# Moving the output scale of an attention projection into its weight, and the product's copy to ScalarE

## The chip, the cores and the metric

The kernel runs on one core of one Trainium2 chip. The metric is the device time of one execution in microseconds (us), from the first to the last instruction and what little lies around them. Lower is better.

## The reference

One transformer block with adaptive layer norm: attention whose four linear layers use binary weights, then a mixture of experts. The input x is 1024 rows of 512 (fp32). Cut to what matters here:

```python
mod = (silu(c) @ wmod).reshape(1, 6, 1, 512)
sa, ca, ga, sb, cb, gb = mod[:, 0], mod[:, 1], ..., mod[:, 5]
ga = (2 * (ga >= 0) - 1) * maximum(abs(ga), 0.25)      # gb alike

def bitnet_linear(x, weight, scale_param):
    s = maximum(mean(abs(weight), axis=1), 1e-08)
    y = einsum('bsi,oi->bso', x, sign(weight / s[:, None]))
    y = y * (s * scale_param)[None, None, :]
    return nan_to_num(y, nan=0.0, posinf=1e6, neginf=-1e6)

h = layernorm(x) * (1 + ca) + sa
q, k, v = bitnet_linear(h, ...)        # 32 query heads, 8 key/value heads, 16 wide
out = softmax(q @ k.T / 4) @ v
x = x + ga * bitnet_linear(out, o_weight, o_scale)
h = layernorm(x) * (1 + cb) + sb       # layernorm adds 1e-5 to the variance
x = x + gb * (moe(h) + shared(h))      # 16 experts, top 2; a shared SwiGLU of 512
```

## The kernel before

The rows are held as 8 tiles of 128. Five engine queues are written out by hand and meet at semaphores; there is no scheduler. The stages are: layer norm and the q, k, v projections; attention in 8 groups (one for each key/value head), each in two halves of 512 query columns; the output projection with the second layer norm; the gate (router); 31 expert tiles; and the end, where expert results are gathered and added.

**Attention.** For each half of a group, VectorE takes row maxima of scores (L900), splits them into parts (L921 to L924), TensorE transposes them, VectorE copies them out (L932), and SyncE's `load_max` (L289) sends them by two small DMAs into two rows of `q_ring`. The exact scores of the half (`score`, L1308) contract with those rows, so TensorE waits for that DMA. ScalarE takes the exponentials (L706), and `pv` (L1322) multiplies by v. SyncE stores each half's result to memory and reads it back transposed with the sums; VectorE inverts the sums (L938); SyncE spreads them over partitions (`inv`, L325); GpSimd's `divide` (L552) multiplies. `copy_v` (L506) prepares v for a group two ahead.

**GpSimd before and during attention.** It splits the late query units (L482 to L494). Then it finishes `rows[:, 2, :]`, the output scale s times o_scale (L519, L520), and the two gate rows ga and gb (`keep_from_zero`, L470 to L474, twice). Then it clears `c_bc` (L525) and issues `zero_rows` (L556), DMAs that write zeros over the buffer `rows_d` in memory, where the experts' input rows are scattered later: one tile and then ten tiles at this point, ten more in each of two later rounds. After that come the divisions, `copy_v` and the loads of expert weights (L532).

**The output projection.** TensorE multiplies each of the 8 tiles of `oT` by `signw_o`, the signs of the weight, four fp32 matmuls a tile (L1141), into three PSUM banks in turn (`ps[:, t % 3, :]`). Tile t waits until the bank of tile t - 3 was read (`o_mm_read`). Tiles 4 to 7 also wait for the last division, which GpSimd makes between its second and third tile. VectorE's `norm_and_scale(t, u)` works on projection tile t and on the layer norm statistics of tile u = t - 2: scale the product from PSUM into `h2` (L974), statistics (L977), the mask of values that are not finite (L982), the clamp (L983), the mean and variance (L986), the replacement (L989), the add of epsilon (L993), the predicated copy (L996), then, after ScalarE's square root (L721), a reciprocal and a shift (L999, L1000). GpSimd multiplies by ga and adds the residual (L582, L584), which gives the x that the statistics of the tile need two steps later. ScalarE's `normalise` (L725) writes h2.

After four normalised tiles TensorE transposes them by chunks of columns (L1418). ScalarE's `modulate` (L733) copies two chunks after tile 3 and the other two after tile 4; then `shared_up(0)` and the gate's logits follow on TensorE (both L1141).

```python
for t in range(TT):
    deviation(t)
    normalise(t)
    if t in (TT // 2 - 1, TT // 2):
        modulate(0, (0, 1) if t < TT // 2 else (2, 3))
```

Of the kernel before, what the change touches and what calls it, by code (L numbers as in the profile page):

```python
# [4 lines left out]
P = 128  # L5
S = 1024
D = 512
KC = D // P
TT = S // P
# [23 lines left out]
LN_EPS = 1e-5  # L33
# [23 lines left out]
def build(nc, x, wqkv, wo, qk_scale, v_scale, o_scale, gate, wgu, wd, sgu, sd, c, wmod, out):  # L57
# [7 lines left out]
    with ctx:  # L65
        def sb(name, shape, dt=f32):
            return ctx.enter_context(nc.sbuf_tensor(name, shape, dt))

        def sem(name):
            return ctx.enter_context(nc.semaphore(name))  # L70
# [33 lines left out]
        heads = sb("heads", [P, P])  # L104

# [116 lines left out]
        z_scaled, x_added = sem("z_scaled"), sem("x_added")  # L222
        h2_ready, h2_t, h2T_ready, logits = sem("h2_ready"), sem("h2_t"), sem("h2T_ready"), sem("logits")
# [212 lines left out]
        def _(pool):  # L436
# [5 lines left out]
            pool.wait_ge(consts, 4)  # L442
# [14 lines left out]
            pool.wait_ge(consts, 12)  # L457
# [5 lines left out]
            def link(ins):  # L463

                linked[0] += 1
                ins.then_inc(pool_chain, 1)
                pool.wait_ge(pool_chain, linked[0])
# [52 lines left out]
            link(nc.gpsimd.tensor_tensor(rows[:, 2, :], rows[:, 2, :], o_mean, ALU.mult))  # L520
            pool.wait_ge(mod_read, 2)
# [98 lines left out]
        def _(act):  # L620
# [97 lines left out]

            def deviation(t):
                act.wait_ge(var_ready, 3 + t)  # L720
                nc.scalar.activation(rstd[:, t:t + 1], rstd[:, t:t + 1], ACT.Sqrt).then_inc(std_ready, 1)  # L721
# [19 lines left out]

            for t in range(TT):
                deviation(t)
                normalise(t)
                if t in (TT // 2 - 1, TT // 2):
                    modulate(0, (0, 1) if t < TT // 2 else (2, 3))
# [51 lines left out]
        def _(dve):  # L798
# [165 lines left out]
            def norm_and_scale(t, u):  # L964

                if t == 0:

                    dve.wait_ge(oT_ready, 2 * NKV - 1)
                if t == TT // 2:
                    dve.wait_ge(oT_ready, 2 * NKV)  # L970
                if t is not None:
                    v = h2[:, t, :]
                    dve.wait_ge(o_mm, t + 1)
                    V.tensor_tensor(v, ps[:, t % 3, :], rows[:, 2, :], ALU.mult).then_inc(o_mm_read, 1)  # L974
# [3 lines left out]
                if t is not None:  # L978
                    dve.wait_ge(o_mm_read, t + 1)
                    if t > 0:  # L980
                        dve.wait_ge(z_ready, t)
                    V.tensor_scalar(zm, v, 0.0, 0.0, ALU.mult, ALU.not_equal)  # L982
                    clamped = later(V.tensor_scalar(za, v, BIG, -BIG, ALU.min, ALU.max))  # L983
                if u is not None:
                    dve.wait_ge(dve_chain, stats_done)
                    mean_done = later(V.bn_aggr(mv[:, u, :], stats[:, u, :]))  # L986
                if t is not None:
                    dve.wait_ge(dve_chain, clamped)
                    replaced = later(V.scalar_tensor_tensor(out=za, in0=v, scalar=0.0, in1=za, op0=ALU.max,  # L989
                                                            op1=ALU.min))  # L990
                if u is not None:
                    dve.wait_ge(dve_chain, mean_done)
                    V.tensor_scalar(rstd[:, u:u + 1], mv[:, u, 1:2], LN_EPS, None, ALU.add).then_inc(var_ready, 1)  # L993
                if t is not None:
                    dve.wait_ge(dve_chain, replaced)
                    V.copy_predicated(v, zm, za).then_inc(z_ready, 1)  # L996
# [21 lines left out]
            dve.wait_ge(consts, 12)  # L1018
# [118 lines left out]
        def _(pe):  # L1137
# [25 lines left out]
            pe.wait_ge(consts, 12)  # L1163
# [233 lines left out]
            pe.wait_ge(sign_ready, 2)  # L1397
# [207 lines left out]
```

## Time and profile before

| what | value |
|---|---|
| time, three runs | 730.14 us median (729.75 to 732.99) |
| the profiled execution: its own time | 731.57 us |
| its span, first to last instruction | 730.0 us |
| TensorE busy | 656.9 us (90%) |
| VectorE busy | 496.1 us (68%) |
| ScalarE busy | 357.8 us (49%) |
| GpSimd busy | 196.0 us (27%) |
| granted TensorE clock, mean | 0.96 of full speed |

PE is TensorE's matmuls, PEld its weight loads, DVE is VectorE, ACT is ScalarE, POOL is GpSimd, SP is SyncE; SPq is SyncE's queue issuing a DMA. A time at the start of a row is in us from the span's start. "Busy" counts instructions that compute; an engine that waits inside an instruction is counted as busy. Attention runs from about 97 to 463 us, the output projection and second layer norm from 463 to 501 us, the gate and the shared experts' first part to about 570 us, the experts to about 691 us.

### The profile page before, as it was taken

To read this page: it belongs to the slowest core of one execution; us is meant where nothing else is said; L and a number is where in the kernel's file an instruction comes from. 1 tells how busy PE (TensorE), PEld (TensorE's weight loads), DVE (VectorE), ACT (ScalarE), POOL (GpSimd) and SP (SyncE) were. 2 spreads that over 40 slices of the span, in tenths; PEclk is the share of its full clock that TensorE was granted. 3 is DMA by queue.
4 is the path that set the end of the run, shared out by engine and by line. 5 is a ranking of instruction groups with operands and counts; after the bars stand their busy time and mean duration, and the time that the engine had idled before them with its cause. 6 is when DMAs were issued, how large, how long until landed. Compare 5 with 4: busy or idle time off the path is not lost.

```text
span 730.0 us, 11225 instructions
## 1 busy us (share of the span) xinstructions
PE 656.9 (90%) x3197; PEld 308.7 (42%) x3198; DVE 496.1 (68%) x982; ACT 357.8 (49%) x451; POOL 196.0 (27%) x200
## 2 busy tenths in 40 slices
PE   3898999998999999999999998996999999999992
PEld 2563443333333333333333332333754566666540
DVE  6786568997989989889899990397241344444254
ACT  2542157676767777677676778315300133333211
POOL 3009999991001010010100100264034000000074
PEclk9999679999999999999999999998699999999997
DMA  8762121225406232162324511243124144445273
GB/s 324 313 165 68 36 53 53 81 88 192 130 24 239 73 102 68 29 237 73 99 63 144 195 31 31 63 207 129 44 84 174 44 145 144 144 144 160 85 206 139
DMA packets 37755, 88.03 MB, mean 121 GB/s; under 512 B 9632, under 2 KB 10272, under 8 KB 35680
## 3 DMA queue, kind: packets, MB, share of 16 engines
q1 hardware_dynamic: 26352, 49.40, 21.7%
q0 software_dynamic: 6912, 30.15, 12.0%
q10 hardware_dynamic: 4464, 8.13, 3.0%
q8 instruction: 16, 0.26, 0.1%
q14 instruction: 11, 0.09, 0.0%
HBM read 55.28 MB, written 32.11 MB: 120 GB/s over the span
## 4 chain that ended last, share of the span: by engine, by line
PE 59%; DVE 21%; DMA 8%; issue 6%; POOL 2%; ACT 2%; SPq 1%; DVEq 0%; POOLq 0%; ACTq 0%
PE ps L1141 21%; PE ps L1281 14%; PE ps L1322 13%; DVE mxh L900 13%; PE ps L1493 4%; DMA rt<-o_d 2%; PE ps L1467 2%; POOL wgu_sb L608 2%; DMA sgu_sb<-in_wqkv 2%; PE ps L1308 1%; PE ps L1487 1%; DVE tmp L983 1%; DMA q_ring<-rt 1%; DMA o_d<-r 1%; PE ps L1147 1%
## 5 line engine op out<-in xcount | busy, mean ns | idle before, releaser
L900 DVE TENSOR_REDUCE mxh<-ps 128x1 f32<-128x512 f32 x512 | 319.5, 682 | 51.6 <-PE ps L1281 45.3
L706 ACT ACTIVATE rx<-ps 128x1024 f32<-128x1024 f32 x256 | 250.7, 1022 | 103.0 <-PE ps L1308 102.4
L1281 PE MATMUL ps<-k_ring,q_ring 48*128 48x512 f32 x512 | 193.2, 465 | 18.1 <-DVE mxh L900 11.0
L1281 PEld LDWEIGHTS ps<-k_ring,q_ring 48*128 48x128 f32 x512 | 83.6, 188 | 193.1 <-DVE mxh L900 167.7
L1308 PE MATMUL ps<-q_ring,k_ring 50*128 50x512 f32 x512 | 151.3, 438 | 3.1 <-DMA q_ring<-rt 1.7
L1322 PE MATMUL ps<-rx,r 128*32 128x512 f32 x1024 | 139.7, 618 | 0.8 <-ACT rx L706 0.7
L552 POOL TENSOR_TENSOR r<-r (+1 forms) x16 | 20.5, 1280 | 268.0 <-DMA r<-inv_d 267.9
L1308 PEld LDWEIGHTS ps<-q_ring,k_ring 50*128 50x128 f32 x512 | 71.8, 188 | 18.2 <-ACT rx L706 11.6
L1084 DVE TENSOR_SCALAR r<-ps,mcol 128x128 f32<-128x128 f32 x124 | 42.2, 403 | 31.3 <-PE ps L1467 31.3
L1141 PE MATMUL ps<-r,sgu_sb 128*128 128x512 f32 x128 | 59.2, 623 | 2.6 <-ACT r L733 2.6
L1141 PE MATMUL ps<-wgu_sb,r 128*128 x248 | 59.0, 381 | 1.5 <-issue 1.5
L1141 PE MATMUL ps<-r 128*128 128x512 f32 x128 | 55.9, 594 | 1.9 <-POOL r L552 1.9
L608 POOL DMA_INDIRECT wgu_sb<-moe_d,pos x16 | 15.4, 963 | 139.2 <-DMA moe_d<-r 134.7
L1141 PEld LDWEIGHTS ps<-wgu_sb,r 128*128 128x128 f32 x248 | 44.8, 190 | 7.6 <-issue 2.8
L1141 PEld LDWEIGHTS ps<-r,sgu_sb 128*128 128x128 f32 x128 | 25.4, 202 | 33.7 <-issue 30.6
L1141 PEld LDWEIGHTS ps<-r 128*128 128x128 f32 x128 | 24.1, 190 | 33.1 <-issue 30.7
L1322 PEld LDWEIGHTS ps<-rx,r 128*32 128x32 f32 x1024 | 20.3, 109 | 33.3 <-issue 28.9
L1493 PE MATMUL ps<-r 128*128 x62 | 31.7, 592 | 0.0
L1013 DVE TENSOR_TENSOR r<-tmp,ps 128x512 f32<-128x512 f32 x8 | 5.5, 685 | 34.0 <-ACT tmp L740 34.0
L1092 DVE TENSOR_TENSOR r<-r,ps 128x128 f32<-128x128 f32 x31 | 8.9, 288 | 28.6 <-ACT r L759 28.6
L740 ACT ACTIVATE tmp<-ps 128x512 f32<-128x512 f32 x8 | 4.8, 597 | 47.0 <-PE ps L1141 47.0
L771 ACT ACTIVATE r<-ps 128x512 f32<-128x512 f32 x31 | 18.5, 598 | 18.9 <-PE ps L1493 18.9
(186 smaller groups left out, 583.8 us busy)
## 6 DMA issues: line engine op xcount, KB each, us to landing
r<-rows_d SPq DMA_DIRECT2D x31, 256.0 KB, 2.8
moe_d<-r ACTq DMA_DIRECT2D x31, 256.0 KB, 2.2
rows_d<-c_bc POOLq DMA_DIRECT2D x3, 2560.0 KB, 12.7
wgu_sb<-in_wgu POOLq DMA_DIRECT2D x6, 1024.0 KB, 6.0
wgu_sb<-in_wmod SPq DMA_DIRECT2D x1, 4096.0 KB, 26.5
q_ring<-q_parts_d SPq DMA_DIRECT2D x32, 128.0 KB, 2.7
o_d<-r SPq DMA_DIRECT2D x16, 256.0 KB, 2.2
r<-in_wd SPq DMA_DIRECT2D x1, 4096.0 KB, 13.9
```

Of the source, the lines that this page charges most:

```text
L552: nc.gpsimd.tensor_tensor(o, o, inv[rows64, bass.ds(m, 1), half * HALF:(half + 1) * HALF] .rearrange("p a n -> p (a n)"), ALU.mult).then_i ...
L608: nc.gpsimd.indirect_dma_start(out=y_in[:, t, k, :], out_offset=None, in_=moe_d, in_offset=bass.IndirectOffsetOnAxis(ap=pos[:, k, t:t + 1] ...
L706: nc.scalar.activation(probs[:, (2 * s + i) % 4, :], ps[:, 2 * i:2 * i + 2, :].rearrange("p b n -> p (b n)"), ACT.Exp, scale=DH ** -0.5).t ...
L771: nc.scalar.activation(y_sb[:, b, :], ps[:, 6 + b, :], ACT.Copy).then_inc(y_ready, 1)
L900: V.reduce_max(mxh[:, half, at:at + 1], bank, AX).then_inc(max_read, 1)
L1084: last = V.tensor_scalar(xT[:, b, chunk], ps[:, 4 + b, chunk], mcol[:, 3, k:k + 1], mcol[:, 2, k:k + 1], ALU.mult, ALU.add)
L1141: return T.matmul(o, lhsT, rhs, start=(k == 0), stop=(k == n - 1))
L1281: T.matmul(bank, q_ring[rows_, par, half, i, t * P:(t + 1) * P], k_ring[rows_, par, kh * HALF:(kh + 1) * HALF], start=True, stop=True)\
L1308: last = T.matmul(ps[:, 2 * i + j, :], k_ring[rows_, par, kt * P:(kt + 1) * P], q_ring[rows_, par, half, i, :], start=True, stop=True)
L1322: last = T.matmul(ps[32 * hd:32 * hd + 32, 4, :], vg[:, par, kt, :], probs[:, (2 * s + hd % 2) % 4, (hd // 2) * HALF:(hd // 2 + 1) * HALF] ...
L1467: last = T.transpose(ps[:, 4 + b, k * P:(k + 1) * P], xs[:, b, k * P:(k + 1) * P], ident[:])
L1493: T.matmul(ps[:, 6 + b, :], actT[:, b, :], wd_sb[:, bass.ds(e, 1), :].rearrange("p a n -> p (a n)"), start=True, stop=True).then_inc(dn_mm, 1)
```

## The change

GpSimd multiplies the signs of the output weight by the output scale once, after it has finished that scale and before the gate rows (four products of 128x512). TensorE's product is then already scaled. ScalarE copies each product from PSUM to `h2`; VectorE's scaling instruction goes, and its mask, clamp and replacement read the product from PSUM. The bank is free for TensorE after the replacement, not after the scaling. The epsilon is added as the bias of ScalarE's square root, from a new constant `eps`, and VectorE's add goes. ScalarE's order becomes three copies ahead, then in each round the copy of tile t + 3, the square root, the normalisation and, in two rounds, the modulation.

```diff
+        eps = sb("eps", [P, 1])
...
@@ GpSimd
+            nc.gpsimd.memset(eps[:], LN_EPS).then_inc(consts, 1)
...
             link(nc.gpsimd.tensor_tensor(rows[:, 2, :], rows[:, 2, :], o_mean, ALU.mult))
+            pool.wait_ge(sign_ready, 2)
+            for k in range(KC):
+                nc.gpsimd.tensor_tensor(signw_o[:, k, :], signw_o[:, k, :], rows[:, 2, :], ALU.mult)\
+                    .then_inc(wo_scaled, 1)
             pool.wait_ge(mod_read, 2)
             keep_from_zero(rows[:, 0, :])
@@ ScalarE
+            def copy_product(t):
+
+                if t == 0:
+                    act.wait_ge(oT_ready, 2 * NKV - 1)
+                if t == TT // 2:
+                    act.wait_ge(oT_ready, 2 * NKV)
+                act.wait_ge(o_mm, t + 1)
+                nc.scalar.activation(h2[:, t, :], ps[:, t % 3, :], ACT.Copy).then_inc(o_copied, 1)
+
             def deviation(t):
                 act.wait_ge(var_ready, 3 + t)
-                nc.scalar.activation(rstd[:, t:t + 1], rstd[:, t:t + 1], ACT.Sqrt).then_inc(std_ready, 1)
+                nc.scalar.activation(rstd[:, t:t + 1], mv[:, t, 1:2], ACT.Sqrt, bias=eps[:]).then_inc(std_ready, 1)
...
+            for t in range(3):
+                copy_product(t)
             for t in range(TT):
+                if t + 3 < TT:
+                    copy_product(t + 3)
                 deviation(t)
                 normalise(t)
@@ VectorE
             def norm_and_scale(t, u):
-                if t == 0:
-                    dve.wait_ge(oT_ready, 2 * NKV - 1)
-                if t == TT // 2:
-                    dve.wait_ge(oT_ready, 2 * NKV)
                 if t is not None:
-                    v = h2[:, t, :]
-                    dve.wait_ge(o_mm, t + 1)
-                    V.tensor_tensor(v, ps[:, t % 3, :], rows[:, 2, :], ALU.mult).then_inc(o_mm_read, 1)
+                    o, v = ps[:, t % 3, :], h2[:, t, :]
+                    dve.wait_ge(o_copied, t + 1)
                 if u is not None:
                     dve.wait_ge(x_added, u + 1)
                     stats_done = later(V.bn_stats(stats[:, u, :], x_sb[:, u, :]))
                 if t is not None:
-                    dve.wait_ge(o_mm_read, t + 1)
                     if t > 0:
                         dve.wait_ge(z_ready, t)
-                    V.tensor_scalar(zm, v, 0.0, 0.0, ALU.mult, ALU.not_equal)
-                    clamped = later(V.tensor_scalar(za, v, BIG, -BIG, ALU.min, ALU.max))
+                    V.tensor_scalar(zm, o, 0.0, 0.0, ALU.mult, ALU.not_equal)
+                    clamped = later(V.tensor_scalar(za, o, BIG, -BIG, ALU.min, ALU.max))
                 if u is not None:
                     dve.wait_ge(dve_chain, stats_done)
-                    mean_done = later(V.bn_aggr(mv[:, u, :], stats[:, u, :]))
+                    V.bn_aggr(mv[:, u, :], stats[:, u, :]).then_inc(var_ready, 1)
                 if t is not None:
                     dve.wait_ge(dve_chain, clamped)
-                    replaced = later(V.scalar_tensor_tensor(out=za, in0=v, scalar=0.0, in1=za, op0=ALU.max,
-                                                            op1=ALU.min))
-                if u is not None:
-                    dve.wait_ge(dve_chain, mean_done)
-                    V.tensor_scalar(rstd[:, u:u + 1], mv[:, u, 1:2], LN_EPS, None, ALU.add).then_inc(var_ready, 1)
-                if t is not None:
-                    dve.wait_ge(dve_chain, replaced)
+                    V.scalar_tensor_tensor(out=za, in0=o, scalar=0.0, in1=za, op0=ALU.max, op1=ALU.min)\
+                        .then_inc(o_mm_read, 1)
+                    dve.wait_ge(o_mm_read, t + 1)
                     V.copy_predicated(v, zm, za).then_inc(z_ready, 1)
@@ TensorE
-            pe.wait_ge(sign_ready, 2)
+            pe.wait_ge(wo_scaled, KC)
             for t in range(TT):
```

The waits on the count of constants rise by one where they stand.

## Rows read from the trace of the kernel before

**Rows 1.** The page, chain that ended last, share of the span by line.
```profile
PE ps L1141 21%; PE ps L1281 14%; PE ps L1322 13%; DVE mxh L900 13%; PE ps L1493 4%; DMA rt<-o_d 2%; PE ps L1467 2%; POOL wgu_sb L608 2%; DMA sgu_sb<-in_wqkv 2%; PE ps L1308 1%; PE ps L1487 1%; DVE tmp L983 1%; DMA q_ring<-rt 1%; DMA o_d<-r 1%; PE ps L1147 1%
```

**Rows 2.** The chain in order of time, 140 to 190 us (start, us, what).
```profile
163.78 0.71 SPq L289
...
164.53 7.35 DMA q_ring<-rt
```

**Rows 3.** All loads of `q_ring`, 100 to 470 us.
```profile
DMA to landing us min/median/max: 2.3/2.8/3.9
```

**Rows 4.** Timeline of TensorE, 160 to 178 us (start, us; in brackets idle before).
```profile
172.00 0.50 PE L1308 MATMUL ps<-q_ring,k_ring 50*128 50x512 f32 x2 [1.67 <-DMA q_ring<-rt]
```

**Rows 5.** Timeline of GpSimd, 138 to 182 us.
```profile
144.34 1.28 POOL L520 TENSOR_TENSOR rows<-rows,wgu_sb 128x512 f32<-128x512 f32 x1
...
162.32 1.77 POOL L556 DMA_DIRECT2D rows_d<-c_bc  x2 [0.30 <-POOL c_bc L525]
...
178.94 1.27 POOL L552 TENSOR_TENSOR r<-r  x1 [13.53 <-DMA r<-inv_d]
```

**Rows 6.** DMA issues, 163 to 172 us (KB each, us from issue to landing).
```profile
rows_d<-c_bc POOLq DMA_DIRECT2D x1, 2560.0 KB, 10.7
```

**Rows 7.** Timeline of SyncE's queue, the later issues of L289.
```profile
189.19 1.40 SPq L289 DMA_DIRECT2D q_ring<-rt  x2
212.19 1.42 SPq L289 DMA_DIRECT2D q_ring<-rt  x2
234.81 1.41 SPq L289 DMA_DIRECT2D q_ring<-rt  x2
```

**Rows 8.** The chain in order of time, 480 to 600 us.
```profile
480.02 0.68 DVE r L974
...
489.51 0.69 DVE r L974
...
494.16 0.68 DVE r L974
...
498.94 0.81 ACT r L725
...
501.14 12.06 PE ps L1141 x48
```

**Rows 9.** Timeline of the projection's stage, all engines, 462 to 497 us.
```profile
462.79 0.60 ACT L697 ACTIVATE r<-ps 128x512 f32<-128x512 f32 x1 [1.19 <-PE ps L1322]
463.40 1.28 ACT L721 ACT_TABLE_LOAD   x1
...
477.21 1.33 POOL L552 TENSOR_TENSOR r<-r 64x512 f32<-64x512 f32 x1
478.59 14.00 PE L1141 MATMUL ps<-r 128*128 128x512 f32 x32 [1.53 <-POOL r L552]
495.24 1.06 PE L1418 MATMUL ps<-ident,r 128*128 128x128 f32 x8 [2.64 <-ACT r L725]
495.90 1.45 ACT L733 ACTIVATE r<-ps,mcol 128x512 f32<-128x512 f32 x2 [0.81 <-PE ps L1418]
```

**Rows 10.** Timeline of VectorE and GpSimd, 495 to 497 us.
```profile
495.36 0.41 DVE L982 TENSOR_SCALAR tmp<-r 128x512 int32<-128x512 f32 x1
495.46 1.43 POOL L584 TENSOR_TENSOR rx<-wgu_sb,r 128x512 f32<-128x512 f32 x1
495.69 1.49 DVE L983 TENSOR_SCALAR tmp<-r 128x512 f32<-128x512 f32 x1
```

**Rows 11.** Timeline of VectorE near 26 us.
```profile
26.56 0.29 DVE L849 TENSOR_SCALAR tmp<-ps 128x128 f32<-128x128 f32 x1
```

**Rows 12.** Timelines of VectorE and of GpSimd near 82 us.
```profile
81.91 0.16 DVE L885 TENSOR_SCALAR mcol<-ps 128x4 f32<-128x4 f32 x1
...
81.79 1.93 POOL L484 TENSOR_SCALAR r<-r 128x512 f32<-128x512 f32 x1
```

**Rows 13.** Engines by stretch, 502 to 504 us (busy us; then PEclk, DMA share, GB/s).
```profile
502.00:504.00 2.00, 2.00 (x4) 0.81 (x3) 1.97 (x6) 0.60 (x2) 0.59 (x1) 0.50 0.00 0
```

More of the change, by code:

```diff
@@ L222, in build @@
         z_scaled, x_added = sem("z_scaled"), sem("x_added")
+        wo_scaled, o_copied = sem("wo_scaled"), sem("o_copied")
         h2_ready, h2_t, h2T_ready, logits = sem("h2_ready"), sem("h2_t"), sem("h2T_ready"), sem("logits")
@@ L441, in _ @@
             nc.gpsimd.memset(heads[:], 0.0).then_inc(consts, 1)
-            pool.wait_ge(consts, 4)
+            nc.gpsimd.memset(eps[:], LN_EPS).then_inc(consts, 1)
+            pool.wait_ge(consts, 5)
             for k in range(KC):
@@ L456, in _ @@
                            allow_small_or_imprecise_dtypes=True).then_inc(consts, 1)
-            pool.wait_ge(consts, 12)
+            pool.wait_ge(consts, 13)
             nc.gpsimd.memset(v_sb[:, :, :, DH:2 * DH], 1.0).then_inc(v_ones, 1)
@@ L1016, in _ @@
             shared_mult(0)
-            dve.wait_ge(consts, 12)
+            dve.wait_ge(consts, 13)
             def bc(a):
@@ L1161, in mod_columns @@
                 to_columns(o, row_st[:, r % 2, :], 0, KC).then_inc(cols_mm, 1)
-            pe.wait_ge(consts, 12)
+            pe.wait_ge(consts, 13)
             def transpose_xn(half):
```

## The prediction

> **What bounds the kernel now.** I read the page's chain by line first. TensorE leads, but VectorE's maxima and two DMAs stand in it, among them `q_ring<-rt`, a transfer of 8 KB that has 1% of the span [rows 1]. A change that moves GpSimd's work may touch it, so I read the chain in order of time there, and then at the projection, where the rest of the change lies.
>
> In attention the second half of group 1 waits. SyncE issues its row maxima at 163.78 us, and the second of the two DMAs takes 7.35 us in the chain [rows 2], where such a load lands in 2.8 us at the median and 3.9 at most [rows 3]. TensorE idles 1.67 us for it, until 172.00 [rows 4]. What is in the way: GpSimd issues `zero_rows` at 162.32 [rows 5], 2560 KB of it landing 10.7 us later [rows 6], so it fills the DMA engines until about 172. The loss is more than the idle time, since TensorE's clock falls after it. Halves of one kind show it: from this issue to the next is 189.19 - 163.78 = 25.41 us, a group later 234.81 - 212.19 = 22.62 [rows 2, 7]. The stall costs 2.79 us.
>
> In the projection the chain runs through VectorE. Its step from tile 5 to tile 6 is 494.16 - 489.51 = 4.65 us; in the step of tile 6 it ends in the normalisation of tile 4 at 498.94, two modulations, and TensorE from 501.14, which then works 12.06 us without a wait [rows 8]. TensorE's four tiles take 14.00 us from 478.59 [rows 9], 3.50 each, so they end at 492.59 and TensorE waits for VectorE, not VectorE for it.
>
> **The change, part by part.**
>
> *GpSimd's four products of 128x512.* One such product takes 1.28 us [rows 5]: 4 x 1.28 = 5.12 us more before the gate rows, all of them on GpSimd alone. Everything behind moves 5.1 us: the gate rows, the clearing, `zero_rows`, the first division, `copy_v` and the first load of experts. The next division waits 13.53 us for its DMA [rows 5], so 5.1 us is covered, and `copy_v` behind it with it; without that cover 5.1 us would reach TensorE at the next group. But the zeros now start at 162.32 + 5.12 = 167.44. The row maxima, issued at 163.78 with 1.4 to 1.6 us for the two issues, land by 163.78 + 0.71 + 3.9 = 168.4, and at the median duration by 167.3. TensorE wants them at 172.00 - 1.67 = 170.33. The stall goes: -2.79 us. The zeros take their 10.7 us until about 178, and the next row maxima are issued at 189.19 - 2.8 = 186.4; nothing that TensorE waits for lies between. SyncE's `inv` and the loads of q for group 3 meet the zeros, and both are wanted much later. Bounds: 0 if the zeros still meet the maxima, 2.8.
>
> *The output projection on VectorE.* The scaling goes: 0.69 us [rows 8], 0.61 of a step, because instructions overlap by 0.08 (the mask of 0.41 us starts at 495.36, the clamp at 495.69 [rows 10]). The mask and the clamp change source. From SBUF the one takes 0.41 us, but the other 1.49, because GpSimd's add started 0.23 us before it and it ends only after that [rows 10]. From PSUM: a tensor_scalar of 128x128 takes 0.29 us [rows 11], and the scaling, a PSUM reader of 128x512, 0.69 [rows 8]; I take 0.69 for each. Does it wait for GpSimd? One PSUM tensor_scalar ran from 81.91 to 82.07, inside a GpSimd instruction of 81.79 to 83.72, and took 0.16 [rows 12]: it did not. So 0.41 + 1.49 = 1.90 becomes 1.38: -0.52. Bounds: from 0.41 each (-1.08) to a wait in both, below. VectorE's add of epsilon lies where it waits for the replacement anyway: 0, and at most one of the smallest instructions (0.16, [rows 12]). The new step is 4.65 - 0.61 - 0.52 = 3.5 us.
>
> The Trainium skill ("VectorE: DVE Perf Modes", "Why PSUM operands drop a tier") speaks against this part: a PSUM source loses the double rate of fp32 tensor_scalar. The row at 0.29 us for 128 columns agrees. The same notes ("SBUF — State Buffer", "SBUF: two separate sides") have only double-port instructions or two SBUF inputs wait for GpSimd, and a PSUM reader is neither; by that the step is again about 3.5 us.
>
> *What is late next.* 3.5 us is TensorE's own 3.50 a tile. So the stage becomes TensorE's. Its second four tiles start when the last division ends. That division starts at 477.21, right after GpSimd's add of tile 1 [rows 9]. The first tile is seen 0.45 us later by GpSimd (copy 0.60, then 0.69 + 0.69 instead of 0.69 + 0.41 + 0.41, partly overlapped), the second 0.7 us earlier, as its clamp no longer waits 1.1 us. So the division and TensorE's start come 0.7 us earlier: 477.9, and the tiles end at 477.9 + 14.0 = 491.9.
>
> ScalarE: eight copies at 0.60 us [rows 9] lie under TensorE's 3.5 a tile. The table load of 1.28 us for the square root, now at 463.40 with ScalarE idle behind it, moves behind the fourth copy, which waits for tile 3 until about 477.2. It ends at 477.2 + 0.6 + 1.3 = 479.1. VectorE's first reciprocal waits for it, and with square root, reciprocal and shift (some 0.2 each, an estimate from the smallest instruction [rows 12] with its wait) the next step starts at about 480.0 us; now it starts at 480.02 [rows 8], no later. The gain of the first three steps is lost there. From 480.0 three steps of 3.5 bring the normalisation of tile 3 to about 491.7, together with TensorE's 491.9.
>
> Then, in ScalarE's order: first transposed chunk 495.90 - 495.24 = 0.66, two modulations 1.45 [rows 9], the copy of tile 7, 0.65, which now stands between them and the square root of tile 4: 491.9 + 0.66 + 1.45 + 0.65 = 494.7. Square root, reciprocal and shift, 0.2 each and 0.5 more because the shift waits for GpSimd's multiplication: 495.8. Normalisation 0.81 and the other two modulations 1.4: TensorE starts at 498.1 instead of 501.14 [rows 8]. That is -3.0 us; -3.6 if the shift slips in. The other four tiles have TensorE's 12.06 us as cover, as before, and their steps are shorter.
>
> *The clock.* At 502 to 504 us the granted clock is 0.50, half of 2.4 GHz [rows 13], after TensorE's idle time ahead of it; 3 us of its dense work lie in that. The idle time is now about 3.6 us in one piece instead of two of 2.6. I take it as equal: 0, with 1.5 us either way.
>
> *The rest.* The memset of `eps` stands ahead of constants that are wanted us later: 0. The square root's bias: 0.
>
> **Sum.** 731.57 - 2.8 - 3.0 = 725.8 us for an execution like the profiled one, whose span is 730.0. The runs' median is 1.43 below it, 730.14, so 724.3 for the median.
>
> **The rivals.**
>
> *The stall stays, only the projection gains.* If GpSimd reached the zeros no later, or the maxima were issued later, or the moved DMAs found another transfer on the path, only 3.0 us are left: 727.1. For it: the margin is 170.33 - 168.4, 2 us in the worst case. Against it: all the terms are rows. 13%.
>
> *The projection gains nothing, only the stall goes.* ScalarE has a copy between the modulations and the square root, the table load on the path, and TensorE's bank is free only after the replacement, 2.0 us or more later than before. If that costs a step (3 us), or the clock is low under all of the shared experts' first product, it is 730.14 - 2.8 = 727.3. For it: the order. Against it: each bank has two tiles of slack. 13%.
>
> *Slower: the readers of PSUM wait for GpSimd too.* Mask and clamp would then each meet one of GpSimd's two instructions a step, wait 0.6 and 1.4 us, and delay the next of GpSimd's: about 5.85 us a step instead of 4.65. Over the five steps that count, +6, against -2.8: 733.3. Its point: from 4.65 - 3.5 = 1.1 us of waiting a step the stage gains nothing, and from 1.7 (2.8 over five steps on top) the whole kernel is slower. For it: exactly this happens to the SBUF readers [rows 10]. Against it: the one PSUM reader that is covered whole [rows 12]. 5%.
>
> *The change does not do what it says*: mask and clamp from PSUM at 0.41 us would change little, because TensorE and ScalarE's order set the end; it is inside the forecast. *Neither part gains*: 730, 4%.
>
> **The numbers.** The forecast has 65%: 724.3 with its own range 722.0 to 726.0. What a measurement of this kernel can tell from no change is about 0.5%, 3.65 us, so anything below 726.5. Both single gains lie just above that, at 0.4%. Faster 0.68 (the forecast and a bit of the single gains with a good clock), same 0.27, slower 0.05. The range reaches from 721.8 (both gains, the shift slipping in, the clock not falling) to 728.5, which takes in the single gains and leaves out the slow case.
>
> **What would show it.** In the trace after: `zero_rows` issued near 167.4; no TensorE wait for `q_ring<-rt`; the two issues of L289 22.6 us apart; TENSOR_SCALAR on PSUM at 0.69 with no long ones; steps of 3.5 us in the second four tiles; a table load near 478; the first modulation right behind TensorE's transposes; the shared experts' product 5.8 us earlier in the span. It would be wrong if the maxima's DMA still took 7 us, if a PSUM reader of 1.2 us or more appeared, or if a new TensorE wait for `copy_v` or for a bank did.

## The result: 0.6% faster, and outside the range all the same

| kernel | median | runs | ratio to before, 95% interval |
|---|---|---|---|
| before, three runs shown ahead of the prediction | 730.14 us | 3 | |
| before, with the runs beside the changed kernel | 733.85 us | 20 | 1 |
| after | 730.03 us | 20 | 0.9936 [0.9914, 0.9958] |

The change saves 0.64% (0.42 to 0.86), 4.7 us of 733.85; the medians alone stand 3.8 us apart, inside that interval. I forecast 5.8 us. The predicted time, 724.3 us (721.8 to 728.5), missed the measured 730.03 for two reasons. The larger is not in the change: the kernel before itself ran at 733.85 us over 20 runs (728.71 to 739.66), 3.7 us above the three from which I started. The rest is in the terms: one of the two was worth more than forecast, the other nothing in this profile.

The profiled execution after took 730.5 us, its span is 729.0 and its mean clock 0.953. The chain by line of its page answers to [rows 1]: VectorE's line of the projection and `q_ring<-rt` are gone from it.

```profile
PE ps L1150 24%; PE ps L1331 14%; PE ps L1290 14%; DVE mxh L920 14%; PE ps L1502 4%; PE ps L1476 2%; POOL wgu_sb L615 2%; DMA sgu_sb<-in_wqkv 2%; DMA rt<-o_d 2%; PE ps L1317 2%; PE ps L1156 1%; PE ps L1496 1%; ACT rx L713 1%; DVE rt L941 1%; DMA wgu_sb<-moe_d,pos 1%
```

**The projection.** The timeline of all engines after, 477 to 508 us, answers to [rows 8, 9] (start, us, engine and line; idle before in brackets).

```profile
477.33 1.27 POOL L559 TENSOR_TENSOR r<-r 64x512 f32<-64x512 f32 x1
477.84 1.36 DVE L1005 COPY_PREDICATED r<-tmp 128x512 f32<-128x512 int32 x1
478.00 0.60 ACT L733 ACTIVATE r<-ps 128x512 f32<-128x512 f32 x1 [2.83 <-PE ps L1150]
478.62 1.28 ACT L737 ACT_TABLE_LOAD   x1
478.65 14.00 PE L1150 MATMUL ps<-r 128*128 128x512 f32 x32 [0.69 <-POOL r L559]
...
484.05 0.69 DVE L991 BATCH_NORM_STATS2 stats<-rx 128x6 f32<-128x512 f32 x1
487.50 1.30 POOL L589 TENSOR_TENSOR r<-r,rows 128x512 f32<-128x512 f32 x1 [0.87 <-DVE r L1005]
487.57 0.69 DVE L991 BATCH_NORM_STATS2 stats<-rx 128x6 f32<-128x512 f32 x1
488.18 0.67 DVE L995 TENSOR_SCALAR tmp<-ps 128x512 int32<-128x512 f32 x1
488.77 0.68 DVE L996 TENSOR_SCALAR tmp<-ps 128x512 f32<-128x512 f32 x1
488.87 1.27 POOL L591 TENSOR_TENSOR rx<-wgu_sb,r 128x512 f32<-128x512 f32 x1
491.11 0.69 DVE L991 BATCH_NORM_STATS2 stats<-rx 128x6 f32<-128x512 f32 x1
...
493.13 1.45 ACT L749 ACTIVATE r<-ps,mcol 128x512 f32<-128x512 f32 x2 [1.09 <-PE ps L1427]
494.47 0.59 ACT L733 ACTIVATE r<-ps 128x512 f32<-128x512 f32 x1
494.95 0.30 ACT L737 ACTIVATE rstd<-mv,eps 128x1 f32<-128x1 f32 x1
495.48 0.39 DVE L1009 SCALAR_TENSOR_TENSOR shift<-mv,rstd 128x1 f32<-128x1 f32 x1
496.62 1.43 ACT L749 ACTIVATE r<-ps,mcol 128x512 f32<-128x512 f32 x2
498.10 9.82 PE L1150 MATMUL ps<-r,sgu_sb 128*128 128x512 f32 x16 [2.81 <-ACT r L749]
```

VectorE's step is 487.57 - 484.05 = 3.52 and 491.11 - 487.57 = 3.54 us, where it was 4.65. The table load is where it was expected. The shared experts' product starts at 498.10. Measured from the stage's first product (463.97 after, 463.09 before) the stage takes 34.13 us instead of 501.14 - 463.09 = 38.05: 3.9 us less, 0.9 more than forecast.

VectorE's groups after, 463 to 513 us (count | busy us, mean ns of one | idle before): both new PSUM readers take 0.68 us, with no long ones.

```profile
L996 DVE TENSOR_SCALAR tmp<-ps 128x512 f32<-128x512 f32 x8 | 5.4, 679 | 0.0
L995 DVE TENSOR_SCALAR tmp<-ps 128x512 int32<-128x512 f32 x8 | 5.4, 676 | 12.9 <-ACT r L733 12.9
```

**Attention.** The timelines of GpSimd and of SyncE's queue after answer to [rows 5, 7].

```profile
168.32 1.77 POOL L563 DMA_DIRECT2D rows_d<-c_bc  x2 [0.30 <-POOL c_bc L532]
...
141.37 1.39 SPq L291 DMA_DIRECT2D q_ring<-rt  x2
167.82 1.41 SPq L291 DMA_DIRECT2D q_ring<-rt  x2
190.46 1.40 SPq L291 DMA_DIRECT2D q_ring<-rt  x2
```

`zero_rows` starts behind the maxima, TensorE has no wait for `q_ring<-rt`, and that half takes 190.46 - 167.82 = 22.64 us, 2.8 less than the 25.41 of before. But the half ahead of it takes 167.82 - 141.37 = 26.45 us; before it took 23.48. The two together are 49.09 us after and 48.89 before: nothing gained. The stretches of the profile after (busy us of PE, PEld, DVE, ACT, POOL, then granted clock, DMA share, GB/s) say where the 3 us went.

```profile
141.00:152.00 11.00, 11.00 (x47) 4.60 (x47) 6.69 (x13) 4.81 (x6) 10.47 (x12) 0.53 0.34 92
153.00:164.00 11.00, 10.46 (x68) 4.08 (x60) 10.13 (x17) 8.45 (x10) 10.41 (x8) 1.00 0.23 66
...
497.00:502.00 5.00, 3.90 (x5) 1.82 (x6) 4.48 (x12) 2.43 (x6) 2.75 (x3) 0.50 0.00 0
```

From 141 to 152 us TensorE had a clock of 0.53; before it had 1.00 there. So the questions were: does the change cause that fall or only meet it, what is the delay of the zeros worth, and is anything lost behind the projection, where the clock is 0.50 again and the first product took 9.82 us against 8.59 before?

### The profile page after: what moved, and what is told of

It reads as the page before. It is cut to its first block, busy times and chain, and to the rows that moved or that the text cites. A ratio compares the mean times of both kernels' runs of the same rounds, so it can differ in the third digit from the quotient of the medians.

```text
span 729.0 us, 11222 instructions
## 1 busy us (share of the span) xinstructions
PE 661.6 (91%) x3197; PEld 312.9 (43%) x3198; DVE 488.5 (67%) x966; ACT 362.5 (50%) x459; POOL 200.0 (27%) x205
## 4 chain that ended last, share of the span: by engine, by line
PE 64%; DVE 18%; issue 6%; DMA 5%; ACT 2%; POOL 2%; SPq 1%; POOLq 0%; DVEq 0%; ACTq 0%
PE ps L1150 24%; PE ps L1331 14%; PE ps L1290 14%; DVE mxh L920 14%; PE ps L1502 4%; PE ps L1476 2%; POOL wgu_sb L615 2%; DMA sgu_sb<-in_wqkv 2%; DMA rt<-o_d 2%; PE ps L1317 2%; PE ps L1156 1%; PE ps L1496 1%; ACT rx L713 1%; DVE rt L941 1%; DMA wgu_sb<-moe_d,pos 1%
## 5 line engine op out<-in xcount | busy, mean ns | idle before, releaser
L1290 PEld LDWEIGHTS ps<-k_ring,q_ring 48*128 48x128 f32 x512 | 84.4, 190 | 193.8 <-DVE mxh L920 167.4
```

Source lines behind the costliest of these rows:

```text
L1290: T.matmul(bank, q_ring[rows_, par, half, i, t * P:(t + 1) * P], k_ring[rows_, par, kh * HALF:(kh + 1) * HALF], start=True, stop=True)\
```

## The experiments

**Each part alone, and both kernels again.** First the kernel before with four more products on GpSimd, whose results nobody reads, so that only the delay is left:

```diff
             link(nc.gpsimd.tensor_tensor(rows[:, 2, :], rows[:, 2, :], o_mean, ALU.mult))
+            for k in range(KC):
+                link(nc.gpsimd.tensor_tensor(sign_row, rows[:, 2, :], o_mean, ALU.mult))
```

> The kernel before, with four idle products of 128x512 added on GpSimd where the changed kernel scales the weight; they write a scratch row and nothing uses them, so only the 5.2 us of delay of the zeroing DMAs is tested. Theory A (the stall of group 1 is a collision with the zeroing, and the delay removes it): zero_rows is issued near 167.6 instead of 162.3, TensorE does not wait for q_ring<-rt, the issues of L289 around it are 22.6 us apart instead of 25.4, and the time is 2.8 us below before, ratio 0.996. Rival B (the stall only moves, or a low clock elsewhere takes its place as in the one profile of after, where the half before it took 26.4 instead of 23.5): the interval of 25.4 is gone but the sum of the two halves stays near 48.9, and the ratio is 1.000.

Then the changed kernel with the wait on `sign_ready` and the four products of the weight moved behind GpSimd's DMA of `sgu` into `sgu_sb`, near 405 us, so that only the projection differs:

```diff
-            pool.wait_ge(sign_ready, 2)
-            for k in range(KC):
-                nc.gpsimd.tensor_tensor(signw_o[:, k, :], signw_o[:, k, :], rows[:, 2, :], ALU.mult)\
-                    .then_inc(wo_scaled, 1)
...
             pool.dma_start(sgu_sb[:], sgu).then_inc(sgu_in, 16)
+            pool.wait_ge(sign_ready, 2)
+            for k in range(KC):
+                nc.gpsimd.tensor_tensor(signw_o[:, k, :], signw_o[:, k, :], rows[:, 2, :], ALU.mult)\
+                    .then_inc(wo_scaled, 1)
```

> The changed kernel with the weight's scaling on GpSimd moved to a stretch where it idles near 405 us, behind the zeroing of the first round, so the zeroing is issued at 162.3 as before. Only the projection's part of the change is left. Theory A: the stall of 7 us in q_ring<-rt is back, the stage from the first product to shared_up(0) stays at 34.1 us against 38.05 before, and the time lies between before and after: -3 us by the forecast, ratio 0.996; if the low clock behind the stage gives 2.5 us back, -1.4 us, ratio 0.998. Rival B (the delay of the zeroing brings nothing): the ratio is that of after, 0.9936.

The changed kernel and the kernel before once more, unedited, for their profiles:

> The changed kernel once more, unchanged, for a second profile and in the same rounds as the others. If the low clock from 141.5 to 151.5 us in the first profile of after belongs to the change, it stands here at the same place; if it is the luck of one execution, it does not. Ratio 0.9936 within its interval of 0.0022 either way. The stage from shared_up(0)'s start to the first expert transpose took 70.9 us against 68.4 before: if that belongs to the change it is again above 70, else it is back at 68.4 and the ratio is what parts the cases.

> The kernel before once more, for a second profile. Theory A (the wait of TensorE for q_ring<-rt in the first profile belongs to executions in which the clock does not fall from about 141 to 151 us; else the half before is 3 us longer and the row maxima are wanted after the zeros are through): either a half of 26.4 us and then one of 22.7 without the wait, or 23.5 and then 25.4 with it, in both cases 48.9 to 49.1 us for the two. Rival B (the wait is in every execution of the kernel before): 26.4 and 25.4 can stand together, 51.8 us.

> The kernel before, for a third profile, with the same two cases as for the second one.

| kernel | ratio to before | half from about 141 us, half behind it | wait for q_ring | clock, 141 to 152 us | projection stage |
|---|---|---|---|---|---|
| before | 1 | 23.48, 25.41 | 1.67 | 1.00 | 38.05 |
| before, again | (one time, 733.36 us) | 22.64, 23.76 | 1.24 | 1.00 | 38.05 |
| before, third | (one time, 735.64 us) | 27.04, 22.63 | none | 0.61 | 38.11 |
| delay alone | 0.9999 [0.9968, 1.003] | 26.24, 22.63 | none | 0.65 | 38.10 |
| projection alone | 0.9953 [0.9925, 0.9981] | 26.49, 22.67 | none | 0.69 | 34.12 |
| after | 0.9936 [0.9914, 0.9958] | 26.45, 22.64 | none | 0.53 | 34.13 |
| after, again | 0.9925 [0.9891, 0.9958] | 26.46, 22.64 | none | 0.62 | 34.58 |

The unedited kernel before, in its third profile, shows what I had taken for an effect of the change: the clock falls, the half takes 27.04 us, and there is no wait behind it, though its zeros were not delayed. So the fall does not need the change. Whether the change makes it more frequent is not shown: in this table it stands in one of three profiles of before and in all four of the others.

The stall depends on how far behind the zeros the maxima are asked for. Where the zeros were not delayed, TensorE waited 1.67 and 1.24 us when the issue of the maxima stood 1.5 and 2.4 us behind that of `zero_rows` (at 163.78 and 166.51 us). It did not wait when it stood 5.0 and 4.5 us behind (169.75 us in the third profile, 168.24 in the projection alone): TensorE then no longer wanted them before the zeros were through. A fall of the clock in the half just ahead, worth some 3 us, is enough for that difference.

The profile of before that I predicted from had no fall there. The second had both losses: its fall stands one half earlier (the half from 118.17 to 143.87 us takes 25.70 us, where the first profile has 22.85), and it waited for `q_ring` all the same. Its stalled half is 1.1 us longer than the 22.64 ahead of it, not 2.8. My expectation, 48.9 to 49.1 us for the two halves in either case, missed: they took 46.40 us in the second profile and 49.67 in the third. So did the one for the projection alone, where I expected the stall back. The projection's gain, in contrast, 3.5 to 3.9 us, is there in every profile with that part and in none without it.

**Do PSUM readers wait for GpSimd?** The changed kernel, with the mask and clamp reading ScalarE's copy:

```diff
-                    V.tensor_scalar(zm, o, 0.0, 0.0, ALU.mult, ALU.not_equal)
-                    clamped = later(V.tensor_scalar(za, o, BIG, -BIG, ALU.min, ALU.max))
+                    V.tensor_scalar(zm, v, 0.0, 0.0, ALU.mult, ALU.not_equal)
+                    clamped = later(V.tensor_scalar(za, v, BIG, -BIG, ALU.min, ALU.max))
```

> The changed kernel with mask and clamp reading ScalarE's copy in SBUF again instead of the product in PSUM; the replacement still reads PSUM. Theory A (a reader of PSUM takes 0.68 us and never waits for GpSimd, a reader of SBUF takes 0.42 but waits for GpSimd's instruction): the clamp is again above 1.2 us in most steps, a step of the second four tiles takes about 4.0 us instead of 3.5, and the stage is 36 us, 1.5 to 2 us longer than in the changed kernel, ratio to before 0.996. Rival B (the stage is TensorE's and ScalarE's order sets its end, so VectorE's source does not matter): the stage stays at 34.1 to 34.6 us.

Its timelines of GpSimd and VectorE near 489 us:

```profile
488.11 1.29 POOL L589 TENSOR_TENSOR r<-r,rows 128x512 f32<-128x512 f32 x1 [1.86 <-DVE r L1005]
488.80 0.90 DVE L995 TENSOR_SCALAR tmp<-r 128x512 int32<-128x512 f32 x1
489.48 1.33 POOL L591 TENSOR_TENSOR rx<-wgu_sb,r 128x512 f32<-128x512 f32 x1
489.61 1.48 DVE L996 TENSOR_SCALAR tmp<-r 128x512 f32<-128x512 f32 x1
```

The step is 4.56 us, the stage 36.97 and the ratio 0.9967 [0.9931, 1.0002]. With SBUF sources both instructions end 0.3 us after the GpSimd instruction that each meets; with PSUM sources they take 0.67 and 0.68 us beside the same two (488.18 and 488.77 us in the profile after, above). The rival in which the PSUM readers wait is dead, and reading PSUM in mask and clamp is worth 36.97 - 34.13 = 2.8 of the stage's 3.9 us (2.4 against the second profile of after). I had priced the SBUF step too low in this expectation, because I let only the clamp wait.

**Behind the projection.** Three matmuls on idle data between the last transposes and `shared_up(0)`, whose results nobody reads:

```diff
+            for n in range(3):
+                T.matmul(ps[:, 3, :], ident[:], oT[:, n, 0:HALF], start=True, stop=True)
```

> The changed kernel with three idle fp32 matmuls of 128x512 (0.86 us each, 2.6 us in all) into an unused PSUM bank between the transposes of the first half and shared_up(0), where TensorE idles 2.8 us. Theory A (part of the stage's gain of 3.9 us is given back because the granted clock falls after that idle stretch and shared_up(0) takes 9.8 us instead of 8.6): the clock stays at 1.0, shared_up(0) takes 6.9 us, and the time falls by up to 3 us below after. Rival B (the clock falls whatever is done in that gap, for the transposes ahead of it are too little work): shared_up(0) stays at 8.6 to 9.8 and the time is that of after.

TensorE's timeline there, to be read against the row at 498.10 above:

```profile
495.09 2.74 PE L1451 MATMUL ps<-r,ident 128*128 128x512 f32 x6
498.07 7.13 PE L1150 MATMUL ps<-r,sgu_sb 128*128 128x512 f32 x16 [0.23 <-ACT r L749]
```

The granted clock is 1.00 from 497 to 504 us. The product takes 7.13 us instead of 9.82, and from it to the first expert transpose it is 64.39 us, against 70.77 in the profile after. The ratio is 0.9904 [0.9869, 0.9939], lower than the changed kernel's, with intervals that overlap. Not all of the 6.4 us is a loss of the change: the same stretch takes 68.27, 69.79 and 69.79 us in three profiles of before and 66.88 in the second of after. Nor is all of it a gain of the idle matmuls, because the changed kernel without any kept its clock here too in its second profile (1.00 from 498 to 506 us):

```profile
500.33 7.13 PE L1150 MATMUL ps<-r,sgu_sb 128*128 128x512 f32 x16 [2.81 <-ACT r L749]
```

Over all profiles of the changed kernel and its variants, this product took 7.03 to 7.13 us in the five with idle matmuls and 7.13 to 10.21 us in the five without; the stretch took 64.28 to 67.99 us with and 66.87 to 71.17 without.

Next ScalarE's order is mended too (table load ahead of the copies, the copy of tile 7 and the square root of tile 4 ahead of the first modulations), with three and then with two such matmuls:

```diff
+            nc.scalar.activation(c_si[:, 0:1], eps[:], ACT.Sqrt)
             for t in range(3):
                 copy_product(t)
             for t in range(TT):
-                if t + 3 < TT:
+                if t + 3 < TT and t != TT // 2:
                     copy_product(t + 3)
-                deviation(t)
+                if t != TT // 2:
+                    deviation(t)
                 normalise(t)
+                if t == TT // 2 - 1:
+                    copy_product(t + 4)
+                    deviation(t + 1)
```

> The kernel with the three idle matmuls (e4), and ScalarE's order mended: the table of the square root is loaded ahead of the first copy, by a square root of one column that nothing uses, and the copy of tile 7 and the square root of tile 4 stand ahead of the first two modulations. Theory A (the end of the stage is set by that order): the first reciprocal comes 1.3 us earlier, the shift of tile 4 no longer waits, shared_up(0) starts 0.6 us earlier, the stage takes 33.5 us, and the time is 0.6 us below e4's. Rival B (TensorE's last product and the transposes set it): 34.1 us and no difference. Against before the ratio is 0.990 either way.

> e7 with two idle matmuls instead of three. In e7 the second half of the modulations ended at 496.66 us but TensorE was in the third idle matmul until 497.73. Theory A: shared_up(0) starts at about 33.0 us after the first product instead of 33.96, the clock still holds through it, and the time is 1 us below e7 or e4, ratio to before 0.986 to 0.989. Rival B (two are too few to hold the clock): shared_up(0) takes 8.6 to 9.8 us instead of 7.0 and the gain is lost.

Three matmuls last until 497.73 us, past the modulations (496.66), so the stage took 33.96 us; two leave it 33.23. By these single profiles the order is worth 0.9 us of the stage. The ratios are 0.9865 [0.9823, 0.9907] and 0.9878 [0.9828, 0.9929]; they overlap with each other and with the 0.9904 of the idle matmuls alone, so that the times do not tell the three apart.

**The zeros elsewhere.** `zero_rows` at the end of GpSimd's round instead of at its start, in the kernel before:

```diff
-                zero_rows(i * per, per)
...
+                zero_rows(i * per, per)
```

> The kernel before with the ten-tile zeroing of each round moved from the start of GpSimd's round to its end, some 60 us later in the first round, so that it can't meet the row maxima of group 1. Theory A (the collision is there only in executions whose clock does not fall from 141 to 151 us, and costs 1.1 to 2.8 us there): no wait of TensorE for q_ring<-rt in the profile, and on the mean of the runs at most 1 us, ratio 0.999. Rival B (the collision costs every execution 2.8 us, and the first experiment missed it by chance): ratio 0.996.

It is slower, 1.011 [1.0053, 1.0168]. GpSimd's row and the chain in order of time show why:

```profile
406.77 0.98 POOL L556 DMA_DIRECT2D rows_d<-c_bc  x1
```

```profile
405.68 2.01 DMA o_d<-r
407.71 0.63 SPq L306
408.37 17.60 DMA rt<-o_d
```

The third lot of zeros now stands 1.6 us ahead of another small transfer that TensorE needs, 8 KB of sums. It takes 17.60 us in the chain, and from 425 to 440 us the clock is 0.50, where the kernel before has 1.00. From one issue of the maxima to the next, this half takes 450.28 - 418.77 = 31.51 us; in the kernel before it takes 439.57 - 417.71 = 21.86. GpSimd's load of `sgu`, 2048 KB, is issued at 407.74 us and takes 18.0 us to land, 10.7 before; how much of the 17.60 us belongs to the zeros and how much to that load is not shown. A bulk transfer moved off one small critical one was put onto another.

**What makes the clock fall at 141 us.** In the profiles with the fall TensorE waited, just before it, for VectorE's split of the maxima, and longer than in the others. TensorE's timeline in the kernel before, first and third profile, and in the last kernel below:

```profile
139.03 0.27 PE L1286 MATMUL ps<-ident,rt 128*32 128x128 f32 x1 [0.67 <-DVE rt L924]
```

```profile
141.43 0.27 PE L1286 MATMUL ps<-ident,rt 128*32 128x128 f32 x1 [1.37 <-DVE rt L924]
```

```profile
140.62 0.27 PE L1300 MATMUL ps<-ident,rt 128*32 128x128 f32 x1 [1.46 <-DVE rt L949]
```

The third profile of before, VectorE and GpSimd, shows what lengthened the wait:

```profile
139.68 0.90 DVE L921 TENSOR_TENSOR rt<-mxh 128x16 f32<-128x16 f32 x1
...
139.27 1.28 POOL L487 TENSOR_TENSOR r<-r 128x512 f32<-128x512 f32 x1
```

An instruction on 16 columns took 0.90 us and ended with GpSimd's product. It reads two views of one buffer. So, in the changed kernel, the maximum is taken by a reduction, which has one input:

```diff
-                    step(1, V.tensor_tensor(mxc, pairs[:, :, 0], pairs[:, :, 1], ALU.max))
+                    step(1, V.tensor_reduce(mxc, pairs, AX, ALU.max))
```

> The changed kernel with the pairwise maximum of split_max (a tensor_tensor on two views of one SBUF tile, 0.2 us alone and 0.9 us where GpSimd's product was running) made by a tensor_reduce, which reads one tensor. Theory A (that wait of 0.7 us stretches TensorE's idle time at the end of group 0 from 0.7 to 1.4 us, and after it the clock falls for 10 us and costs 3 us): the reduce takes 0.2 us, the clock stays at 1.0 from 141 to 151 us, the half is 23.5 us instead of 26.4, and the time is 2 to 3 us below the changed kernel's, ratio to before 0.989 to 0.990. Rival B (the clock's fall has another cause, and the wait only goes with it): the half stays at 26 us, ratio 0.993.

VectorE's timeline with it:

```profile
138.99 0.18 DVE L941 TENSOR_REDUCE rt<-mxh 128x16 f32<-128x32 f32 x1
139.21 0.91 DVE L943 TENSOR_SCALAR rt<-rt 128x16 fp32r<-128x16 f32 x1
```

The reduction takes 0.18 us beside GpSimd's product of 138.82 to 140.09 us; the one behind it now meets that product. The Trainium skill ("SBUF — State Buffer", "Who interferes with whom") has `tensor_reduce` never contend with GpSimd on this chip and an instruction with two SBUF inputs contend with one of GpSimd's that reads SBUF; the rows at 0.18 and 0.90 us agree. Here TensorE waited 1.09 us and the clock stayed at 1.00. Ratio 0.9896 [0.9862, 0.993].

All the edits together (order, two idle matmuls, reduction, zeros last), and then, for the question still open, the reduction in the kernel before, without and with the delay of the first experiment:

> All edits together: ScalarE's mended order and two idle matmuls (e8), the zeroing at the end of each round (e9) and the pairwise maximum by a reduce (e10), on top of the changed kernel. If theory A holds for each, the ratio to before is 0.983 (the stage -5 us, the clock behind it -2.5, the clock at 141 us -3, the collision -0.5). If the reduce and the zeroing bring nothing, it is that of e8.

> The kernel before with the pairwise maximum of split_max by a tensor_reduce, nothing else. Theory A (the reduce takes away the clock's fall at 141 us, and then the collision with the zeros shows): the half from about 141 us takes 22.6 to 23.5 us instead of 26.4, TensorE waits 1 us or more for q_ring<-rt in the next half, which takes 23.8 to 25.4 us, and the time is 1 to 2 us below before, ratio 0.998. Rival B (no collision even then): both halves near 22.7, ratio 0.995. Rival C (the reduce has nothing to do with the clock): 26.4 and 22.6, ratio 1.000.

> The same with GpSimd's four idle products of e1_delay_only, so that the zeros come 5.2 us later. Theory A: both halves at 22.6 to 23.5 us and no wait for q_ring<-rt; against f2_before_reduce 1.1 to 2.8 us less, ratio to before 0.995 where f2's is 0.998. Rival B and C: no difference between the two.

And what had helped, without the zeros' move: order, two idle matmuls, reduction.

> e8_two_busy with the reduce: the changed kernel with ScalarE's mended order, two idle matmuls and the pairwise maximum by a reduce. If the gains add, the ratio to before is 0.984; if the reduce's 3 us are not there on top, 0.987.

| kernel | ratio to before | the two halves | wait for q_ring | TensorE's wait near 140 us | clock, 141 to 152 us |
|---|---|---|---|---|---|
| changed, all four edits | 0.9911 [0.9879, 0.9944] | 22.66, 22.64 | none | 0.41 | 1.00 |
| before, reduction | 0.9951 [0.9916, 0.9987] | 23.36, 23.60 | 1.03 | 0.99 | 1.00 |
| before, reduction and delay | 0.9903 [0.9866, 0.9941] | 22.92, 22.67 | none | 1.06 | 1.00 |
| changed, reduction | 0.9896 [0.9862, 0.993] | 22.85, 22.65 | none | 1.09 | 1.00 |
| changed, order, two idle matmuls, reduction | 0.9828 [0.9776, 0.988] | 26.42, 23.55 | 1.00 | 1.46 | 0.57 |

The first and the last row differ only in the place of the zeros: 0.9911 against 0.9828, 0.8% for the zeros at the end of the round (the intervals just meet), as 1.011 was in the kernel before. Of the first row I had expected 0.983.

With the clock kept, the pair that differs in the delay alone shows the mechanism that I forecast: the wait of 1.03 us goes and the two halves take 45.59 us instead of 46.96. That is 1.4 us, half of what I had priced. In time it is 0.9903 against 0.9951, 0.5% or some 3.5 us, but the two intervals overlap.

The last kernel is the fastest of the study, 1.7% below before. Its own profile met both losses nevertheless, and shows how narrow each margin is. Its VectorE, GpSimd, SyncE and TensorE:

```profile
138.77 0.19 DVE L946 TENSOR_REDUCE rt<-mxh 128x16 f32<-128x32 f32 x1
139.20 1.27 DVE L949 SCALAR_TENSOR_TENSOR rt<-rt 128x16 f32<-128x16 f32 x1
...
139.18 1.27 POOL L492 TENSOR_TENSOR r<-r 128x512 f32<-128x512 f32 x1
...
167.43 1.77 POOL L563 DMA_DIRECT2D rows_d<-c_bc  x2 [0.30 <-POOL c_bc L532]
168.31 1.41 SPq L291 DMA_DIRECT2D q_ring<-rt  x2
175.87 0.50 PE L1322 MATMUL ps<-q_ring,k_ring 50*128 50x512 f32 x2 [1.00 <-DMA q_ring<-rt]
```

The reduction was free, but the last of the three small instructions was issued 0.02 us behind GpSimd's next product and lasted with it. TensorE waited 1.46 us, and the clock fell. The half came late, the zeros were issued 0.9 us ahead of the maxima, not behind them, and the stall was back. In the profile after, the zeros are 0.5 us behind: a delay of GpSimd by a fixed 5.1 us beats the maxima only if the half ahead of them is not itself late.

Over all 17 profiles the two groups don't touch. In seven TensorE waited 0.41 to 1.09 us for that transpose, and the clock from 141 to 152 us was 1.00. In ten it waited 1.31 to 1.46, and the clock was 0.53 to 0.85. Both kinds occur in the unedited kernel before. The same holds for the transpose one half earlier. The second profile of before shows it there, with a wait and then the stretch behind it at a granted clock of 0.57:

```profile
116.90 0.27 PE L1286 MATMUL ps<-ident,rt 128*32 128x128 f32 x1 [1.62 <-DVE rt L924]
116.00:124.00 8.00, 7.10 (x28) 2.48 (x28) 5.32 (x9) 3.30 (x4) 7.43 (x9) 0.57 0.27 69
```

The SBUF readers' profile waited 1.57 us there with the same clock, and 14 others waited 0.35 to 1.29 us and kept 1.00. (In the kernel with all four edits the clock was low from 105 to 121 us without such a wait.) So of the 12 profiles without the reduction, only the first of before has neither fall, and it is the one that I predicted from.

The length of this wait is not the whole cause. At 166.88 us in the projection alone TensorE waited 2.00 us for such a transpose, and at 168.28 us in the third profile of before 1.32 us, and the clock stayed at 1.00 behind both. What the reduction shows is that this wait can be shortened and that four of its five profiles then had no fall at 141 us, against 3 of 12 without it.

## Why the prediction was right and wrong

- **Its base.** "The runs' median is 1.43 below it, 730.14": three runs stood for a kernel whose runs lie between 728.71 and 739.66. That is 3.7 of the 5.7 us between 724.3 and 730.03. No term of the change could mend it, and my range, made of the terms' bounds alone, had no share for it. The other 2.0 us are the forecast's 5.8 less the 3.8 between the two medians. (The range's lower end is also 0.4 too low by its own terms: 724.3 - 0.6 - 1.5 = 722.2.)
- **The failed step: "The stall goes: -2.79 us."** The mechanism is as described. The zeros were in the way, the delay takes them behind the maxima (168.32 us, forecast 167.4), the wait is gone and the half takes 22.64 us. But that profile asks late, as the projection alone does, whose zeros were not delayed and which did not wait either; what shows the mechanism is the pair with the reduction, whose wait of 1.03 us goes with the delay. What failed is the size in the mean. I priced it from one execution, and it was the one with the largest stall. The three profiles of before lose 2.8, 1.1 and 0 us by it, so an estimate for the mean is 1.3 us. The delay alone measured 0.9999, which is 0.1 us less with 2.3 either way: that leaves 2.8 out and does not tell 1.3 from nothing. I had read [rows 2, 7] as a stalled half against normal ones, and not asked whether every execution asks for the maxima so soon behind the zeros. A smaller slip had no effect: the row at 162.32 us holds two issues, and the ten tiles went out at 163.08.
- **The projection, -3.0 us, measured -3.9; -3.4 us in time** (0.9953 of 733.85, between 1.4 and 5.5). The mechanism held in each step: 0.68 us for each PSUM reader (0.69 forecast), steps of 3.5, the load of the table at 478.62, the division 0.76 us earlier in the stage (0.7 forecast), the order of modulation, copy and square root. The 0.9 more (0.5 in the second profile of after, whose stage took 34.58 us) is overlap on ScalarE. Its copy starts 1.34 us after modulations of 1.45 us, and the square root 0.48 us after that copy of 0.59; with a shift of 0.39 us, not 0.7, the normalisation of tile 4 starts 31.9 us into the stage where I had 32.7.
- **The bias of the square root, forecast 0,** is 0.30 us (the row at 494.95), where ScalarE's square root without it took 0.20. It lies on the path of tile 4.
- **The clock behind the projection, 0 with 1.5 us either way.** The first product took 9.82 us for 8.59: 1.2 us given back, inside the bounds. In the second profile of after it took 7.13: 1.5 us gained, so the sign itself changes from one execution to the next. Over the stretch to the experts no loss can be told from the spread (66.88 and 70.77 us after, 68.27 to 69.79 before).
- **The rivals.** The PSUM readers that wait (5%) are shown wrong. "The stall stays, only the projection gains" (13%) is nearest to what happened in the mean, by a mechanism that I did not name: not that the zeros still meet the maxima, but that some executions have no stall to remove and others a smaller one. Of the three profiles of before and that of the projection alone, two had none and one had 1.1 us.
- **What would show it.** All the signs came, but for "5.8 us earlier": the shared experts' product starts 3.04 us earlier, because the stage began at 463.97, not 460.3.

## What stays open

Why GpSimd's products meet one of VectorE's three small instructions in some executions and not in others: the first product of the kernel starts between 26.16 and 29.80 us in these profiles, which alone shifts the engines against each other, but no run controls it. Three profiles of before are too few for the share of executions that stall or for that with a fall, and whether the change or the delay makes the fall at 141 us more frequent is open: 1 of 3 in the kernel before, 8 of the 9 edited kernels without the reduction. Why the clock falls behind some of TensorE's waits for the split maxima and not behind others of the same length is open too. Whether the delay and the reduction are each worth their 0.5% isn't settled: the intervals are as wide as that. The move of the divisions or of the late query products off VectorE's small instructions wasn't tried.

## What to carry to other kernels

A stall in one profile may be smaller in the next execution, or absent. Before you price its removal, take two or three profiles, compare the stretch ahead of it, and ask whether the late thing is always wanted so early. Take the base from as many runs as the result. Where VectorE and GpSimd alternate on one tile, let VectorE read PSUM: 0.68 us without a wait beats 0.41 us that become 0.9 or 1.5. Before a bulk transfer is moved, list the small transfers that TensorE needs on both sides of its new place.

## What the runs showed of the hardware

- A VectorE instruction on 16 columns (0.17 to 0.21 us at its shortest) took 0.90, 0.91 and 1.27 us beside a GpSimd product, each ending with it; the reduction of the same data did not wait.
- `copy_predicated` from SBUF took 1.36 us at 477.84, begun while GpSimd's division of 477.33 to 478.60 us ran, and 0.73 us otherwise.
- Behind the projection's gap, 16 matmuls took 7.03 to 7.13 us in all five profiles with idle matmuls in the gap; in five without they took 7.13, 7.13, 8.83, 9.82 and 10.21 us.
- The 8 KB load of `q_ring`, 2.8 us at the median, took 7.35 us in the chain beside 2.5 MB of zeros. The 8 KB of sums took 17.60 us beside 2.5 MB of zeros and a load of 2 MB.
